# Caps for single slots, seven units and regrouped small work in a graph network kernel

**Profiler page.** The page is one execution under the profiler, slowest core; times in us unless marked ns, Lnnn a source line. Parts: engine busy times, 40 slices in busy tenths (PEclk is TensorE's granted clock), DMA queues, the critical chain, the costliest instruction groups (busy, mean ns, idle before and its releaser), DMA issues.

```text
span 475.4 us, 14359 instructions
## 1 busy us (share of the span) xinstructions
PE 447.3 (94%) x3972; PEld 405.0 (85%) x3972; DVE 422.1 (89%) x1992; ACT 363.3 (76%) x1139; POOL 207.0 (44%) x433
## 2 busy tenths in 40 slices
PE   2899999999999999999999999999999999999772
PEld 1688998899999989999998989999998999998652
DVE  2389999999999999999999899999999999999971
ACT  2366778788797878888797888879787887978562
POOL 2014543454455354544535444454535444554631
PEclk9999999999999999999999999999999999999996
DMA  3221001111110011111101111110011110000000
GB/s 100 59 57 30 22 10 34 35 35 35 36 29 26 17 34 37 33 35 36 30 8 35 35 35 35 36 35 16 27 30 36 35 34 13 5 5 8 13 6 17
DMA packets 28248, 14.19 MB, mean 30 GB/s; under 512 B 19333, under 2 KB 28166, under 8 KB 28166
## 3 DMA queue, kind: packets, MB, share of 16 engines
q1 hardware_dynamic: 19462, 11.12, 8.4%
q10 hardware_dynamic: 8704, 2.10, 1.9%
HBM read 11.12 MB, written 2.10 MB: 28 GB/s over the span
## 4 chain that ended last, share of the span: by engine, by line
PE 88%; DVE 6%; SPq 2%; issue 2%; ACT 1%; DMA 0%; POOL 0%; POOLq 0%; DVEq 0%; ACTq 0%
PE pS L640 11%; PE pS L641 11%; PE pG L495 6%; PE pG L474 6%; PE pG L510 5%; PE pU L618 5%; PE pC L685 4%; PE pC L686 4%; PE pU L605 4%; PE pG L480 4%; PE pG L521 3%; PE pG L502 3%; PE pG L486 3%; PE pC L674 3%; PE pC L672 3%; PE pT L461 3%
## 5 line engine op out<-in xcount | busy, mean ns | idle before, releaser
L1235 DVE TENSOR_REDUCE best<-pS 128x38 f32<-128x456 f32 (+8 forms) x352 | 169.9, 506 | 6.8 <-PE pS L641 6.6
L640 PE MATMUL pS<-onehot,vhi 128*128 128x228 f16 (+8 forms) x704 | 129.5, 240 | 4.2 <-DVE best L1235 4.2
L641 PE MATMUL pS<-onehot,vlo 128*128 128x228 bf16 (+8 forms) x704 | 126.9, 240 | 0.0
L1222 DVE TENSOR_SCALAR onehot<-code 128x512 f16<-128x512 f16 (+5 forms) x448 | 91.7, 258 | 0.0
L640 PEld LDWEIGHTS pS<-onehot,vhi 128*128 128x128 f16 x704 | 69.8, 99 | 10.4 <-DVE best L1235 3.3
L641 PEld LDWEIGHTS pS<-onehot,vlo 128*128 128x128 f16 x704 | 66.7, 97 | 12.4
L1482 POOL TENSOR_TENSOR ms<-ru,q 128x128 f32<-128x128 f32 x32 | 14.6, 455 | 97.8 <-ACT ru L907 97.8
L1454 POOL TENSOR_TENSOR vfull<-vv,shift 128x128 f32<-128x128 f32 x32 | 14.7, 459 | 85.0 <-ACT vv L869 84.9
L474 PE MATMUL pG<-adjT,xa 128*65 128x256 f32 x128 | 34.0, 389 | 3.4 <-DMA boutb<-in_L_gnn_bout_dram 3.4
L495 PE MATMUL pG<-adjT,msg 128*128 128x256 f32 x128 | 35.0, 396 | 0.0
L618 PE MATMUL pU<-vv,adjT 128*128 128x129 f32 x256 | 33.8, 275 | 0.0
(11 more groups left out here) (163 smaller groups left out, 1299.5 us busy)
## 6 DMA issues: line engine op xcount, KB each, us to landing
adjn<-in_adj_dram SPq DMA_DIRECT2D x32, 256.0 KB, 2.9
xa<-in_x_dram SPq DMA_DIRECT2D x32, 64.0 KB, 1.9
out_dram<-zo ACTq DMA_DIRECT2D x32, 64.0 KB, 1.7
bias<-in_L_gnn_b_dram SPq DMA_DIRECT2D x2, 64.0 KB
Wst<-in_L_gnn_W_post_dram SPq DMA_DIRECT2D x2, 48.0 KB
Wmx<-in_L_gnn_W_post_dram SPq DMA_DIRECT2D x2, 48.0 KB
W1s<-in_L_gnn_W_dram SPq DMA_DIRECT2D x1, 64.0 KB
W2s<-in_L_gnn_W_dram SPq DMA_DIRECT2D x1, 64.0 KB
```

The source lines that it names most:

```text
L640: mm(dst, vhi[:, par, h, :], oh, start=True, stop=False)
L641: ins = mm(dst, vlo[:, par, h, :], oh.bitcast(bf16), start=False, stop=True)
L1222: v.tensor_scalar(onehot[:, par, :, k, :, 0:c], code[:, cat, :, :].rearrange("p h (k c) -> p h k c", k=NH)[:, :, :, 0:c], float(RANK0 + k ...
L1235: v.tensor_reduce(best1[:, par, :, c0:c1], pS[u % BANKS][:, at:at + w].rearrange("p (k n c) -> p n c k", n=NH, c=c1 - c0), AX, ALU.max).th ...
```

**Old kernel.**

| | before |
|---|---|
| median of 3 runs | 479.27 us |
| profiled execution | 477.19 us, span 475.4 us, granted TensorE clock 0.991 |
| TensorE matmul (PE) busy | 447.3 us, 94% |
| VectorE (DVE) busy | 422.1 us, 89% |
| ScalarE (ACT) busy | 363.3 us, 76% |
| GpSimd (POOL) busy | 207.0 us, 44% |
| chain that ended last | PE 88%, DVE 6%, SP queue 2%, issue 2%, ACT 1% |
| slot matmuls, high and low part | 704 and 704, 129.5 and 126.9 us busy |
| reduction of the slots | 352 instructions, 169.9 us busy |
| one-hots | 448 instructions, 91.7 us busy |

**Computes.**

```python
def gcn(h, adj, W, b):
    return relu(einsum('bij,bjd->bid', adj, h @ W + b))

def pna(x, adj):
    h_mod = concat([x_i, x_j]) @ W_pre + b_pre       # for every pair of nodes n, m
    deg = adj.sum(-1)
    mean = einsum('bnm,bnmd->bnd', adj, h_mod) / maximum(deg, 1)
    var = relu(einsum('bnm,bnmd->bnd', adj, h_mod**2) / maximum(deg, 1) - mean**2)
    mx, mn = max and min of h_mod over m with adj > 0
    m = concat([mean, mx, mn, sqrt(var + 1e-5)])
    amp, att = m * (log(deg + 1) / 4.86), m * (4.86 / maximum(log(deg + 1), 1e-5))
    return concat([x, m, amp, att]) @ W_post + b_post

x = layernorm(x + (gcn(gcn(gcn(x, adj, W0, b0), adj, W1, b1), adj, W2, b2) @ Wout + bout) * nodemask)
x = layernorm(x + pna(x, adj))
```

**Change tried.** Each slot has a cap of its own, and the slots are split into seven units instead of eight. The one-hots of the last five slots are made by one comparison with a table of slot numbers; the one-hot is 1 instead of 0.5. Both layer norms' last step goes from ScalarE to VectorE, the copy of the turned maxima the other way, and the ratios and the amplification scaler from VectorE to GpSimd. Six of the first weights are loaded by ScalarE's queue. The order of the stages changes on every engine: on TensorE the neighbour sums and the numbering go from the end of a turn to the head of the next.

```diff
-    CAPS = (128, 128, 120, 64, 24, 8, 4)
-    WHOLE = 2
+    CAPS = (128, 128, 128, 128, 112, 88, 60, 36, 20, 12, 8, 4, 4, 4)
+    WHOLE, TAIL = 4, 9
-    SORTED_UNITS = (((64, 83, 6),), ((83, 102, 6),), ((102, 120, 6),), ((24, 40, 8),), ((40, 56, 8),),
-                    ((8, 17, 10), (120, 128, 4)), ((17, 24, 10), (4, 8, 12)), ((56, 64, 8), (0, 4, 14)))
+    SORTED_UNITS = (((112, 128, 4), (0, 4, 14)), ((60, 81, 6),), ((36, 54, 7),),
+                    ((81, 88, 6), (54, 60, 7), (8, 12, 10)), ((88, 112, 5),), ((20, 36, 8),), ((12, 20, 9), (4, 8, 11)))
-    LO = 2.0 ** 14
+    LO = 2.0 ** 7
...
# SyncE: the queue of loads
-            w(W0b[0:D, :], W0, gcn_w_loaded)
-            w(W0b[D:D + 1, :], b0[None, :], gcn_w_loaded)
-            w(W1s[:, :], W1, gcn_w_loaded)
-            w(bias[:, 0, :], b1[None, :].to_broadcast([P, H]), gcn_w_loaded)
...
+            w(W0b[0:D, :], W0, w0_loaded)
+            w(W0b[D:D + 1, :], b0[None, :], w0_loaded)
             load(1, 1, 1)
...
# TensorE
             def turn(t):
+                if first(t):
+                    constants()
+                if live(t - 3):
+                    sum_neighbours(t - 3)
                 if live(t - 1):
+                    number(t - 1)
                     agg1(t - 1)
                 if live(t - 4):
-                    slots(t - 4, 7)
+                    turn_best(t - 4)
...
# ScalarE
+            w(W1s[:, :], W1)
+            w(bias[:, 0, :], b1[None, :].to_broadcast([P, H]))
+            w(W2s[:, :], W2)
+            w(bias[:, 1, :], b2[None, :].to_broadcast([P, H]))
+            w(Wouts[:, :], Wout)
+            w(boutb[:, :], bout[None, :].to_broadcast([SPLIT, D]))
...
+            def copy_best(b):
+
+                act.wait_ge(best_turned, b + 1)
+                act.wait_ge(ms_turned, past(b))
+                af(bestT[:, :, :].rearrange("p h d -> p (h d)"), pR[:, 0:N], ACT.Copy).then_inc(bestT_copied, 1)
...
# VectorE
+            def norm1(b, par=None):
+
+                par = spot(b, 2, par)
+                dve.wait_ge(rs1_ready, b + 1)
+                dve.wait_ge(x1_turned, past(b - 1))
+                for h in range(NH):
+                    v.tensor_scalar(x1[:, par, h, 0:D], y[:, h, :], mv1[:, h, 0:1], rs1[:, h:h + 1], ALU.subtract,
+                                    ALU.mult).then_inc(x1_ready, 1)
...
-                    c = P if full else CAPS[k // 2]
-                    v.tensor_scalar(onehot[:, par, :, k, :, 0:c],
+                    c = P if full else CAPS[k]
+                    v.tensor_scalar(onehot[:, par, k, :, :, 0:c],
                                     code[:, cat, :, :].rearrange("p h (k c) -> p h k c", k=NH)[:, :, :, 0:c],
-                                    float(RANK0 + k + 1), HALF, ALU.is_equal, ALU.mult).then_inc(onehot_ready, 1)
+                                    float(RANK0 + k + 1), None, ALU.is_equal).then_inc(onehot_ready, 1)
+
+            def tail_onehots(b):
+
+                cat, c = b % CODES, CAPS[TAIL]
+                dve.wait_ge(slot_done, slots_at(b - 1, -1, False))
+                dve.wait_ge(code_ready, b + 1)
+                dst = onehot[:, b % 2, TAIL:SLOTS, :, :, 0:c].rearrange("p k h n c -> p k (h n) c")
+                codes = code[:, cat, :, :].rearrange("p h (n c) -> p (h n) c", n=NH)[:, None, :, 0:c]
+                v.tensor_tensor(dst, codes.to_broadcast([P, SLOTS - TAIL, NH * NH, c]), numbers[:, :, :, :], ALU.is_equal)\
+                    .then_inc(onehot_ready, SLOTS - TAIL)
...
# GpSimd
+            def ratios(b, par=None):
+
+                par = spot(b, 2, par)
+                pool.wait_ge(rdeg_ready, b + 1)
+                pool.wait_ge(deg_copied, b + 1)
+                pool.wait_ge(ru_ready, past(2 * b))
+                g.tensor_tensor(ratio[:, :], deg[:, par, :], rdeg[:, :], ALU.mult).then_inc(ratio_ready, 1)
+                pool.wait_ge(ratio_ready, b + 1)
+                pool.wait_ge(su_ready, past(2 * b))
+                g.tensor_tensor(slack[:, :], ones[:, 0:NH], ratio[:, :], ALU.subtract).then_inc(slack_ready, 1)
```

More of the change, by code:

```diff
@@ L85, in gcn_pna_program @@
         epscol = sb("epscol", [P, 1])
+        root = sb("root", [1, 1])
         gate = sb("gate", [1, 1])
@@ L128, in gcn_pna_program @@
         vv = sb("vv", [P, NH, 2 * D + 1])
-        onehot = sb("onehot", [P, 2, NH, SLOTS, NH, P], f16)
+        onehot = sb("onehot", [P, 2, SLOTS, NH, NH, P], f16)
+        numbers = sb("numbers", [P, SLOTS - TAIL, NH * NH, CAPS[TAIL]], f16)
         best1 = sb("best1", [P, 2, NH, P])
@@ L144, in gcn_pna_program @@
         att = sb("att", [P, 2, NH])
-        att0 = sb("att0", [P, 2, NH])
+        per_log = sb("per_log", [P, 2, NH])
         q = sb("q", [P, NH, 2 * D])
@@ L304, in gcn_pna_program @@
         out_stored = [sem("out_stored0"), sem("out_stored1")]
+        w0_loaded = sem("w0_loaded")
         gcn_w_loaded = sem("gcn_w_loaded")
+        root_set = sem("root_set")
         N_W = 9
-        N_GCN_W = 8
-        N_CONST = 25
+        N_GCN_W = 6
+        N_CONST = 33
         poolstep = sem("poolstep")
@@ L325, in spot, with every_turn @@
             return b % n if par is None else par
-        def every_turn(eng, turn, flag_step=None):
+        def every_turn(turn, flag_steps={}):
             for t in range(-1, B + 6):
-                if flag_step and t == B + 2:
-                    flag_step()
+                if t in flag_steps:
+                    flag_steps[t]()
                 turn(t)
@@ L350, in takes_to, with bank_of @@
             return sum(len(x) for x in units_of(full)[:u + 1])
+        def bank_of(b, u):
+            return (UNITS * b + u if isinstance(b, int) else u) % BANKS
         def over_flag(eng):
@@ L477, in h1 @@
             def h1(b):
+                if first(b):
+                    pe.wait_ge(w0_loaded, 32)
                 pe.wait_ge(aggT_copied, b + 1)
@@ L482, in msg_1 @@
             def msg_1(b):
+                if first(b):
+                    pe.wait_ge(gcn_w_loaded, 16 * N_GCN_W)
                 pe.wait_ge(h1_relu, b + 1)
@@ L700, in turn @@
                 if live(t - 3):
-                    slots(t - 3, 1)
-                if first(t):
-                    constants()
+                    slots(t - 3, 0)
+                if live(t):
+                    agg0(t)
                 if live(t - 1):
                     msg_2(t - 1)
+                if live(t):
+                    count(t)
+                if live(t - 3):
+                    slots(t - 3, 1)
                 if live(t):
@@ L710, in turn @@
                 if live(t):
-                    count(t)
                     h1(t)
@@ L714, in turn @@
                     turn_x1(t - 2)
+                if live(t - 3):
+                    slots(t - 3, 2)
                 if live(t - 1):
                     agg2(t - 1)
-                if live(t - 3):
-                    slots(t - 3, 2)
                 if live(t):
@@ L724, in turn @@
                     uv(t - 2)
+                if live(t - 3):
+                    slots(t - 3, 4)
                 if live(t - 4):
@@ L731, in turn @@
                 if live(t - 3):
-                    slots(t - 3, 4)
+                    slots(t - 3, 5)
+                if live(t):
+                    turn_perm(t)
                 if live(t + 1):
                     turn_adj(t + 1)
[L735 to L740, removed]
                 if live(t - 3):
                     slots(t - 3, 6)
-                if live(t):
-                    turn_perm(t)
             def sum_over():
@@ L772, in one_round @@
                 finish(v, full=True)
-            every_turn(pe, turn, sum_over)
+            every_turn(turn, {B + 3: sum_over})
             every_round(pe, one_round)
@@ L780, in _, with w @@
             af = nc.scalar.activation
+            def w(dst, src):
+                act.dma_start(dst, src).then_inc(gcn_w_loaded, 16)
+            w(W1s[:, :], W1)
[4 more added lines that the diff above has]
+            w(boutb[:, :], bout[None, :].to_broadcast([SPLIT, D]))
+            act.wait_ge(root_set, 1)
+            af(root[:, :], root[:, :], ACT.Sqrt).then_inc(consts_set, 1)
             act.wait_ge(consts_set, N_CONST)
@@ L845, in sd_1 @@
                 af(sd1[:, :], mv1[:, :, 1], ACT.Sqrt, bias=epscol[:, 0:1]).then_inc(sd1_ready, 1)
[L847 to L854, removed]
             def copy_x1T(b, par=None):
@@ L968, in turn @@
             def turn(t):
+                if live(t - 3):
+                    v_parts(t - 3)
+                if live(t - 4):
+                    scale_uc(t - 4)
+                if live(t - 3):
+                    high_part(t - 3)
+                if live(t - 5):
+                    scale_post(t - 5)
+                if live(t - 1):
+                    copy_permT(t - 1)
+                if live(t - 4):
+                    std(t - 4)
+                if live(t):
+                    copy_adjT(t)
+                if live(t - 2):
+                    sd_1(t - 2)
```

(212 more changed lines are left out.)

56 lines of the change are left out of this document (11 added, 45 removed).

**After the run.** Faster: a run takes 3.1% less time than it did.

The changed kernel takes 464.21 us, the median of 4 runs (464.15 to 464.34), against 479.52 us before (477.31 to 480.01, 4 runs): a ratio of 0.9687, 95% interval 0.9666 to 0.9709. The profiled execution took 464.17 us, its span is 462.4 us. The runs of before spread over 2.7 us; its profiled execution, 477.19 us, was shorter than any of them, so the two traces differ by 13.0 us of span and not by the 15.3 us of the medians.

What follows compares the result with a forecast made beforehand. The prediction took TensorE to bound the kernel. From 479.3 us it subtracted 10.1 (columns), 1 (small waits), 2 (drain) and 1.5 (start), giving 464.7 us; it named 464 us, between 457 and 472.

Steps and rivals of the forecast that it cites:

- the columns of the slot matmuls: TensorE's slot sums: 736 columns fewer per graph at 0.43 ns each, 0.32 us per graph, 10.1 us over 32 graphs.
- Small waits in the steady stretch: Steady stretch: less work on VectorE only removes small waits, perhaps 1 us in all.
- The start: Start of the kernel: six loads leave the queue that ends last, where they took 2.76 us; credited with 1.5 us.
- The drain: End of the kernel, VectorE busy 98%: its shorter work counts and the last normalisation is quicker, 2 us.
- The rival: Each of 32 turns: new orders and GpSimd's ratios leave TensorE waiting half a microsecond, 16 us, to 481 us; chance 0.06 slower.

**Why the prediction was right.**

The main cause is the columns of the slot matmuls. The change cut them from 952 to 860 slots times places, 736 columns less per graph on TensorE, which is busy throughout the steady stretch. The forecast priced them at 0.43 ns each, the distance between the starts of neighbouring matmuls: 0.32 us a turn, 10.1 us in all 32 turns. Measured between the first-layer matmuls of graph 4 and graph 31, the turn fell from 13.66 to 13.35 us, 0.315; over these 27 turns that is 8.5 us, and the columns of the other five graphs fall in the start and the drain, where no run shows them. With as many columns put back into the changed kernel and all else left as changed, the turn was 13.67 us again and the kernel took 472.75 us. With the new caps and units alone in the kernel before, the turn was 13.37 us and the kernel took 467.80 us, which is 11.7 us of the 15.3 us that the whole change brought (479.52 to 464.21 us). The price by starts was right where the mean duration of a matmul would not have been: a matmul of 256 columns lasts 0.27 us and takes 0.11 us of the queue.

That sum came out at 464.7 us and 464 was named; 464.21 us was measured. The mechanism was right, but a hit within half a microsecond is luck: the traces together show 13.0 us of difference where the sum had 14.6, the median of the kernel before lies 2.3 us above its trace, and beside the columns three smaller terms were off or are not settled.

- Small waits in the steady stretch, forecast at 1 us: nothing measurable. The turn fell by the price of the columns and no more, and with VectorE's load given back by 0.97 us of spare fills per graph (VectorE 96% busy instead of 91%) it stayed at 13.35 us.
- The start, forecast at 1.5 us from the six loads moved to another queue: 0.48 us up to graph 4 between the two traces, of which some 0.3 us, by the price of a column, are the columns of the first graph's slots. What the forecast left out is the speed of the matmuls behind the wait for the last weight. The weight did land 2.9 us sooner (13.69 to 10.76 us) and the first graph's first-layer matmul started 0.95 us sooner (15.21 to 14.26 us), but matmuls of 256 columns then took 0.43 us from start to start until 22 us, where in the trace before they had come to 0.22 us at 20 us, and the same matmul of the second graph started 0.5 us later (22.31 to 22.83 us). With 36 spare matmuls in TensorE's wait for that weight, all later ones ran at the shorter distance until the drain, that matmul started at 18.24 us, and the kernel took 459.38 us, 4.8 us less. Whether 1.5 us was the right size for the loads is not settled: with the old loads graph 4 is reached at 50.13, 50.56 and 51.67 us in three traces, with the new ones at 48.69, 49.29 and 49.65 us. In the pair of them whose matmuls became fast at the same time (20.2 us) the new start is 1.44 us ahead, columns included.
- The drain, forecast at 2 us from a VectorE that is relieved of work: 4 us between the two traces (56.4 to 52.4 us from graph 31's first-layer matmul to the end). The size was off, and the reason is shown only in part. The new caps and units alone, put into the kernel before, took 1.9 us off. The other 2 us come with the new orders and the moved work, which no run separated. The spare fills on VectorE lengthened the drain by 0.8 us, which is within the 0.9 us by which two drains of the same code differ, and they put back only 3.0 of the 5.4 us that VectorE lost there. The columns don't show in it: with them put back into the changed kernel, the drain was 51.9 us.

The rival, that the new orders and the ratios on GpSimd would leave TensorE waiting half a microsecond a turn, did not come: TensorE is 100% busy from 100 to 400 us and the turn fell by the whole price of the columns.

VectorE's relief was not without use. When the same 736 columns were taken off the kernel before, with VectorE untouched, the turn came to 13.40 us instead of 13.35, with VectorE 95% busy; over 27 turns that is 1.5 us. The spare fills made VectorE just as busy in the changed kernel without costing anything, so it is not the amount of its work that counts there but where it stands in the order; that is argued from these two runs and not shown by one of its own.

What stays open is the last 2.3 us of the medians. The kernel before spread from 476.61 to 480.42 us over all runs, and its profiled execution was near the lower end. The point at which the matmuls become fast moves from 20 to 22.5 us among the traces, which is of that size. The granted clock points the same way: of fourteen repeats of the kernel before, the seven under 478 us had a mean of 0.989 or more, and the seven over 479 us one of 0.988 or less. Where in those longer runs the clock was lower no trace shows.

**What to carry to other kernels.**

On an engine that is always busy, price a change by the distance between the starts of its instructions, and check the sum with marks in the trace: one instruction of an early and of a late item splits a time into start, turns and drain, and terms that are off cannot hide behind each other. Take more than one trace before you believe a difference of a microsecond in the start or the drain. Before you pull loads forward at the start, look at how long the first matmuls take; if they take twice their usual time, an earlier start may buy little, and spare matmuls in the wait gave 4.8 us here. Giving an engine its old load back with idle fills is a cheap way to see whether its relief was worth anything, in the stretch where the fills really put the load back.

**What the runs showed of the hardware.**

Idle time of TensorE at the start cost more than the wait itself. With a wait from 6.4 to 10.8 us, matmuls ran at half speed until 22 us (0.43 us from start to start for 256 single-precision columns, 0.22 us afterwards), though the engine was in use with small gaps (10.7 of 11.2 us busy); with 36 spare matmuls from 6.27 us on, which left 1.2 us of the wait, the real work began at the same 10.76 us but ran fast from there to the drain, and the kernel was 4.8 us shorter. The moment of the change is not fixed by what runs at the start: with the same start, the matmuls became fast at 20.2, 20.6 and 22.0 us in three traces. Narrow slot matmuls cost by column down to 80 columns (0.04 us from start to start), though each has a weight load of its own that lasts 0.10 us: those loads overlap and add nothing to the distance.
